# Quantised feed-forward: four buffers on its way down, token extremes taken in the attention, weights quantised in the first feed-forward

## The edit

It moves three pieces of work. The weights of the quantised feed-forward are loaded with those of the first feed-forward (`l0_ffn`) and quantised there, on GpSimd beside the chunks, then turned and copied at that stage's end. The extremes of the tokens are taken by two reductions for each tile in the projected attention. The way down has four product buffers (the halves of `work1` and `work2`), four buffers for the rounded product (in `xT`) and four PSUM banks in place of two of each, and VectorE multiplies two steps ahead in place of one. Cut to its core:

```diff
@@ -805,10 +805,16 @@
     s3 = sb("s3", [P, P])
     srcs = [(w1, "l0f_w1"), (w2, "l0f_w2"), (h1, "l0f_h1"), (h2, "l0f_h2"), (w3, "l0f_w3"), (s, "l0f_s"),
             (s3, "l0f_s3")]
+    BLOCK, NBL = 32, 9 * P // 32
+    lw, lq, big, inv = sb("lw", [P, 9 * P]), sb("lq", [P, 9 * P]), sb("big", [P, NBL]), sb("inv", [P, NBL])
+    srcs += [(lw, "l1f_w")]
...
+                pe.wait_ge(lq_step, 5)
+                for n in range(9):
+                    last = pe.transpose(m.B[n // 8][:, n % 8 * P:n % 8 * P + P], lq[:, n * P:n * P + P], m.ident[:])
+                last.then_inc(lq_turned, 1)
...
+                act.wait_ge(lq_turned, 1)
+                act.copy(m.l1f_wT[:, 0:8].rearrange("p n k -> p (n k)"), m.B[0][:])
+                act.copy(m.l1f_wT[:, 8], m.B[1][:, 0:P])
...
+            @block.gpsimd
+            def _(pool):
+                pool.wait_ge(blocks_scaled, 1)
+                pool.tensor_tensor(blocks(lq), blocks(lw), spread_heads(inv[:], BLOCK), ALU.mult).then_inc(lq_step, 1)
+                pool.wait_ge(lq_step, 1)
+                pool.tensor_scalar(lq[:], lq[:], 7.0, -8.0, ALU.min, ALU.max).then_inc(lq_step, 1)
+                pool.wait_ge(lq_step, 2)
+                pool.tensor_scalar(lq[:], lq[:], ROUND, None, ALU.add).then_inc(lq_step, 1)
+                pool.wait_ge(lq_step, 3)
+                pool.tensor_scalar(lq[:], lq[:], -ROUND, None, ALU.add).then_inc(lq_step, 1)
+                pool.wait_ge(lq_step, 4)
+                pool.tensor_tensor(blocks(lq), blocks(lq), spread_heads(big[:], BLOCK), ALU.mult).then_inc(lq_step, 1)
...
+                dve.tensor_reduce(big[:], blocks(lw), AX, ALU.max, apply_absolute_value=True).then_inc(blocks_found, 1)
                 dve.tensor_scalar(s3[:], s3[:], m.tanh_g[:, 4:5], None, ALU.mult).then_inc(scaled, 1)
+                dve.wait_ge(blocks_found, 1)
+                dve.tensor_scalar(big[:], big[:], 1.0 / 7.0, 1e-12, ALU.mult, ALU.max).then_inc(blocks_found, 1)
+                dve.wait_ge(blocks_found, 2)
+                dve.reciprocal(inv[:], big[:]).then_inc(blocks_scaled, 1)
...
+                    if projected:
+                        for n, op in ((0, ALU.max), (1, ALU.min)):
+                            dve.tensor_reduce(m.ends[:, n, bass.ds(t, 1)], m.X[:, t, :], AX, op)
...
-    wT = sb("wT", [P, 3 * F, P])
+    wT = m.l1f_wT
...
-    ends = sb("ends", [P, 2, NT])
+    ends = m.ends
...
-    prod, oq = halves(work1), halves(work2)
     prod4 = halves(work1) + halves(work2)
     hin = [xT[:, j * FC:(j + 1) * FC] for j in range(4)]
+    oq = hin
+    down_banks = [m.A_all[:, j * CH:(j + 1) * CH] for j in range(4)]
...
-                dve.tensor_reduce(ends[:, 0], m.X[:], AX, ALU.max)
-                dve.wait_ge(loaded_w, 16)
-                then(dve.tensor_reduce(big, blocks(w), AX, ALU.max, apply_absolute_value=True))
-                then(dve.tensor_scalar(big, big, 1.0 / 7.0, 1e-12, ALU.mult, ALU.max))
-                dve.reciprocal(inv, big).then_inc(w_scaled, 1)
-                then(dve.tensor_reduce(ends[:, 1], m.X[:], AX, ALU.min))
...
-                dve.wait_ge(w_kept, 1)
...
                 def multiply(it, j):
-                    dve.wait_ge(rounded_o[j], past(it))
-                    c = it * 2 + j
-                    dve.tensor_tensor(prod[j], chunk_of(gateq, c), chunk_of(upq, c), ALU.mult)\
-                       .then_inc(producted[j], 1)
+                    c = it * 4 + j
+                    dve.wait_ge(rounded_o, done(it, j, 4))
+                    dve.tensor_tensor(prod4[j], chunk_of(gateq, c), chunk_of(upq, c), ALU.mult).then_inc(producted, 1)
 
                 def update(it, j):
-                    xs = m.X[:, bass.ds(it * 8 + 4 * j, TPC), :]
-                    dve.wait_ge(down[j], past(it + 1))
-                    dve.scalar_tensor_tensor(xs, m.A[j][:, 0:CH].rearrange("p (t w) -> p t w", t=TPC), col(OUT), xs,
-                                             ALU.mult, ALU.add).then_inc(added[j], 1)
+                    xs = m.X[:, bass.ds(it * 16 + 4 * j, TPC), :]
+                    dve.wait_ge(down, done(it, j))
+                    dve.scalar_tensor_tensor(xs, down_banks[j].rearrange("p (t w) -> p t w", t=TPC), col(OUT), xs,
+                                             ALU.mult, ALU.add).then_inc(added, 1)
 
                 def measure(it, j):
-                    dve.wait_ge(added[j], past(it + 1))
+                    dve.wait_ge(added, done(it, j))
                     for t in range(TPC):
-                        dve.bn_stats(m.S6[:, it * 8 + 4 * j + t, :], m.X[:, it * 8 + 4 * j + t, :])
+                        dve.bn_stats(m.S6[:, it * 16 + 4 * j + t, :], m.X[:, it * 16 + 4 * j + t, :])
 
                 def step_o(it, j):
-                    at(it, j, 1, multiply, CHUNK_PAIRS)
-                    at(it, j, -1, update, CHUNK_PAIRS)
-                    at(it, j, -2, measure, CHUNK_PAIRS)
-
-                steps(dve, step_o, CHUNK_PAIRS)
-
-            @block.gpsimd
-            def _(pool):
-                blocks = lambda x: x.rearrange("p (n k) -> p n k", k=BLOCK)
-                pool.wait_ge(w_scaled, 1)
-                pool.tensor_tensor(blocks(q), blocks(w), spread_heads(inv, BLOCK), ALU.mult).then_inc(w_clipped, 1)
-                pool.wait_ge(w_clipped, 1)
-                pool.tensor_scalar(q, q, 7.0, -8.0, ALU.min, ALU.max).then_inc(w_clipped, 1)
-                pool.wait_ge(w_rounded, 2)
-                pool.tensor_tensor(blocks(q), blocks(q), spread_heads(big, BLOCK), ALU.mult).then_inc(w_made, 1)
+                    at4(it, j, 2, multiply, QCH)
+                    at4(it, j, -1, update, QCH)
+                    at4(it, j, -2, measure, QCH)
+
+                steps4(dve, step_o, QCH)
...
-                act.wait_ge(w_clipped, 2)
-                act.activation(q, q, ACT.Identity, bias=rnd[:]).then_inc(w_rounded, 1)
-                act.wait_ge(w_rounded, 1)
-                act.activation(q, q, ACT.Identity, bias=unrnd[:]).then_inc(w_rounded, 1)
-                act.wait_ge(w_turned, 1)
-                act.copy(wT[:].rearrange("p n k -> p (n k)"), m.A_all[:, 0:3 * F * P]).then_inc(w_kept, 1)
...
                 def round_o(it, j):
-                    act.wait_ge(producted[j], past(it + 1))
-                    act.wait_ge(down[j], past(it))
-                    act.activation(oq[j], prod[j], ACT.Identity, scale=col(O_F), bias=rnd[:]).then_inc(rounded_o[j], 1)
+                    act.wait_ge(producted, done(it, j))
+                    act.wait_ge(down, done(it, j, 4))
+                    act.activation(oq[j], prod4[j], ACT.Identity, scale=col(O_F), bias=rnd[:]).then_inc(rounded_o, 1)
 
                 def unround_o(it, j):
-                    act.wait_ge(rounded_o[j], past(it + 1))
-                    act.activation(oq[j], oq[j], ACT.Identity, bias=unrnd[:]).then_inc(unrounded_o[j], 1)
+                    act.wait_ge(rounded_o, done(it, j))
+                    act.activation(oq[j], oq[j], ACT.Identity, bias=unrnd[:]).then_inc(unrounded_o, 1)
 
                 def step_o(it, j):
-                    at(it, j, 1, round_o, CHUNK_PAIRS)
-                    at(it, j, 0, unround_o, CHUNK_PAIRS)
-
-                steps(act, step_o, CHUNK_PAIRS)
+                    at4(it, j, 1, round_o, QCH)
+                    at4(it, j, 0, unround_o, QCH)
+
+                steps4(act, step_o, QCH)
...
-                pe.wait_ge(w_made, 1)
-                for n in range(3 * F):
-                    last = pe.transpose(m.A_all[:, n * P:n * P + P], q[:, n * P:n * P + P], m.ident[:])
-                last.then_inc(w_turned, 1)
...
                 def contract(it, j):
-                    pe.wait_ge(unrounded_o[j], past(it + 1))
-                    pe.wait_ge(added[j], past(it))
+                    pe.wait_ge(unrounded_o, done(it, j))
+                    pe.wait_ge(added, done(it, j, 4))
                     for t in range(TPC):
                         for o in range(F):
-                            last = pe.matmul(m.A[j][:, t * P:t * P + P], oq[j][:, o * CH + t * P:o * CH + t * P + P],
+                            last = pe.matmul(down_banks[j][:, t * P:t * P + P],
+                                             oq[j][:, o * CH + t * P:o * CH + t * P + P],
                                              wT[:, 2 * F + o], start=(o == 0), stop=(o == F - 1))
-                    last.then_inc(down[j], 1)
+                    last.then_inc(down, 1)
 
                 def step_o(it, j):
-                    at(it, j, 0, contract, CHUNK_PAIRS)
-
-                steps(pe, step_o, CHUNK_PAIRS)
+                    at4(it, j, 0, contract, QCH)
+
+                steps4(pe, step_o, QCH)
```

More of the change, by code:

```diff
@@ L807, in l0_ffn @@
             (s3, "l0f_s3")]
+    BLOCK, NBL = 32, 9 * P // 32
+    lw, lq, big, inv = sb("lw", [P, 9 * P]), sb("lq", [P, 9 * P]), sb("big", [P, NBL]), sb("inv", [P, NBL])
+    srcs += [(lw, "l1f_w")]
+    blocks = lambda x: x[:].rearrange("p (n k) -> p n k", k=BLOCK)
```

(26 more changed lines are left out.)

## The program it belongs to

```python
def act_qdq(x):
    qmax = 2.0 ** (ACT_BITS - 1) - 1.0
    scale = jnp.maximum(jnp.max(jnp.abs(x)) / qmax, 1e-12)
    return jnp.clip(jnp.round(x / scale), -qmax - 1.0, qmax) * scale
...
def lpbq_dequant(w):
    O, I = w.shape
    qmax = 2.0 ** (W_BITS - 1) - 1.0
    wb = w.reshape(O, I // BLOCK, BLOCK)
    s = jnp.maximum(jnp.max(jnp.abs(wb), axis=-1, keepdims=True) / qmax, 1e-12)
    wq = jnp.clip(jnp.round(wb / s), -qmax - 1.0, qmax) * s
    return wq.reshape(O, I)
x = act_qdq(x)
up = act_qdq(x @ lpbq_dequant(w_up).T)
gate = act_qdq(x @ lpbq_dequant(w_gate).T)
...
gate = act_qdq(gate * sig)
o = act_qdq(gate * up)
return o @ lpbq_dequant(w_down).T
```

## Baseline

| What | us |
|---|---|
| median of 3 runs (4012.78 to 4019.44) | 4015.04 |
| the profiled execution, its own time | 4015.35 |
| its span | 4013.3 |
| PE busy | 3349.7 (83%) |
| DVE busy | 2453.3 (61%) |
| ACT busy | 1688.9 (42%) |
| POOL busy | 1160.2 (29%) |

### Its profile

The page is one execution under the profiler, slowest core; times in us unless marked ns, Lnnn a source line. Parts: engine busy times, 40 slices in busy tenths (PEclk is TensorE's granted clock), DMA queues, the critical chain, the costliest instruction groups (busy, mean ns, idle before and its releaser), DMA issues. The chain is left out here.

```text
span 4013.3 us, 89633 instructions
## 1 busy us (share of the span) xinstructions
PE 3349.7 (83%) x31371; PEld 2158.5 (54%) x31371; DVE 2453.3 (61%) x5071; ACT 1688.9 (42%) x3145; POOL 1160.2 (29%) x1452
## 2 busy tenths in 40 slices
PE   3787999998888694469985998579999788999976
PEld 1454454444666442456673665346666455666644
DVE  7665111112677779558867676867777446777755
ACT  1233222222677346345531222446666225666522
POOL 1662000000222100024420000257677106767610
PEclk8676999999899897679977998989999899999988
DMA  4211000000000005011100001200000110000011
GB/s 135 52 43 39 0 0 0 0 0 7 13 13 12 7 32 220 0 29 45 45 25 1 0 0 40 68 25 9 9 8 5 29 30 14 9 8 9 4 34 55
DMA packets 163474, 107.77 MB, mean 27 GB/s; under 512 B 91390, under 2 KB 151980, under 8 KB 162348
## 3 DMA queue, kind: packets, MB, share of 16 engines
q1 hardware_dynamic: 161788, 104.02, 8.9%
q10 hardware_dynamic: 1584, 2.44, 0.2%
HBM read 68.52 MB, written 16.78 MB: 21 GB/s over the span
## 5 line engine op out<-in xcount | busy, mean ns | idle before, releaser
L2265 POOL TENSOR_TENSOR la_turned<-la_turned,la_sines 128x1024 f32<-128x1024 f32 x128 | 301.5, 2356 | 141.9 <-DVE la_sines L2191 141.9
L877 DVE TENSOR_TENSOR l0f_y<-A,l0f_s 128x512 f32<-128x512 f32 x16 | 11.1, 692 | 463.4 <-PE A L844 463.4
L2259 POOL TENSOR_TENSOR la_scaled<-la_turned,la_rlen 128x1024 f32<-128x1024 f32 x128 | 243.5, 1902 | 16.9 <-POOL la_rlen L2252 13.5
L1144 POOL COPY l1x_vd<-half 128x16 f32<-128x16 f32 x8 | 1.2, 211 | 649.6 <-POOLq L48 649.6
L2161 ACT ACTIVATE la_sq<-A 128x1024 f32<-128x1024 f32 x128 | 131.2, 1025 | 107.4 <-PE A L2311 83.0
L2183 DVE TENSOR_TENSOR la_turned<-A,la_cos 128x1024 f32<-128x1024 f32 x128 | 155.7, 1216 | 28.7 <-ACT la_sq L2161 14.4
L2145 ACT ACTIVATE la_prob<-la_prob 128x512 f32<-128x512 f32 x128 | 80.7, 630 | 204.2 <-DVE la_prob L2204 204.2
L2196 DVE TENSOR_REDUCE la_length<-la_sq 128x16 f32<-128x1024 f32 x128 | 155.2, 1212 | 0.0
L2499 ACT ACTIVATE gg_gate<-B,gg_b 128x512 f32<-128x512 f32 (+1 forms) x96 | 65.9, 686 | 211.5 <-PE B L2525 211.5
L2201 DVE TENSOR_REDUCE la_top<-B 128x8 f32<-128x512 f32 x128 | 88.6, 692 | 108.4 <-PE B L2324 108.4
L2331 PE MATMUL B<-la_wo,la_oT 128*128 128x128 f32 x1024 | 149.2, 289 | 2.7 <-ACT la_oT L2141 2.7
(11 more groups left out here) (444 smaller groups left out, 9176.2 us busy)
## 6 DMA issues: line engine op xcount, KB each, us to landing
l1f_spill<-l1f_work SPq DMA_DIRECT2D x16, 768.0 KB, 3.2
l1f_xT<-l1f_spill SPq DMA_DIRECT2D x16, 768.0 KB, 6.0
l2x_ctx<-in_ctx SPq DMA_DIRECT2D x128, 64.0 KB, 2.2
memory_vd<-vd SPq DMA_DIRECT2D x64, 68.0 KB
X<-in_x SPq DMA_DIRECT2D x4, 1024.0 KB, 6.6
gates_rows<-in_ctx_rows SPq DMA_DIRECT2D x16, 256.0 KB, 2.8
memory_ctxT<-in_ctxT SPq DMA_DIRECT2D x64, 64.0 KB, 1.9
l1x_ctxT<-in_ctxT SPq DMA_DIRECT2D x64, 64.0 KB
```

Source lines behind the costliest of these rows:

```text
L2259: pool.tensor_tensor(by_head(scaled), by_head(turned), spread_heads(rlen[j % 2][:], W3), ALU.mult)\
L2265: pool.tensor_tensor(turned[j % 2][:], turned[j % 2][:], sines[j % 2][:], ALU.add)\
```

## Forecast, written ahead of the run

No engine limits the way down but a closed ring; opened, PE sets the pace. From 4015 us, less 60 (way down) and 20.5 (stage start), plus 1 (reductions) and 1.5 (weights): 3937 us, range 3926 to 3955.

## Timing with the edit

Change in run time: -2.4%.

The changed kernel takes 3920.3 us (median of four runs, 3918.5 to 3923.9) against 4015.5 us of the kernel before: a ratio of 0.9763, 95% interval 0.9746 to 0.9780, 95 us less. The profiled execution has a span of 3916.6 us against 4013.3 us. Of the kernels further down, one of the four executions with ScalarE's order alone had a lower granted clock throughout (0.869 in place of 0.913) and took 4095.7 us; it is left out of that kernel's median and ratio.

A forecast was written before the change was run, and what follows sets the result against it.

The forecast's parts named there:

- the wait for the contraction: Way down: the next rounding waits for PE's contraction, 4.80 us idle; with four buffers it waits three chunks back.
- the pace after the ring opens: Way down: PE sets the pace, 3.7 us a chunk with gaps; fifteen intervals save 4.3 us each, 64.
- a cold start: Way down: about 4 us taken off the 64 us saved, leaving 60.
- The start of the stage: Start of the quantised feed-forward: scaling, one maximum and its spreading stay at about 3.5 us, 20.5 us go.
- The reductions in the attention: Attention: two reductions per tile, 0.58 us together, fit into VectorE's 1.04 us idle; 1 us counted for the last tiles.
- The weights' tail in the first feed-forward: End of the first feed-forward: turning and copying the weights adds 1.5 us; load and rounding run beside other work.
- The way in which the kernel could have become slower: Way down gains nothing, reductions add 37 us on the attention's tile paths: 4033 us; chance of slower 0.03.

The follow-up runs named there:

- ScalarE's order alone: Kernel before, two buffers kept, with unround_o of a chunk issued ahead of round_o of the next in the way down: 3949.9 us, ratio 0.9839.
- the places alone: Kernel before with the tiles of turned weights and extremes resident from the start, no work moved or added: 4014.9 us, ratio 1.0002.

## Afterwards

### Why the prediction was right and wrong

The forecast was 3937 us with a range of 3926 to 3955 us; measured were 3920.3 us, faster as forecast and below the range. By the two traces 96.7 us went where 78 were forecast: 10.5 us more in the way down and 9.9 us in the attention, while 4.5 us came back in the passes between them.

The main cause of the outcome is the way down, the last pass of the quantised feed-forward. With its four buffers put in alone the kernel went from 4016.2 to 3946.2 us, 70.0 of the 95 us. What had held the pass was a closed ring through ScalarE: the unrounding of a chunk stood in ScalarE's queue behind the rounding of the next chunk, and that rounding waited for the contraction of the chunk before. A chunk took 8.0 us, about the sum of rounding (1.67), unrounding (1.56) and contraction (4.57), while no engine was busy more than 61% of the time. With two buffers and only these two ScalarE instructions exchanged, the pass took 60.4 us, as short as with four buffers (60.8 us alone, 61.4 us in the changed kernel). So the ring was closed by the order and the two buffers together, and changing either one opens it. The forecast named the wait for the contraction and was right that more buffers open the ring; it held ScalarE's order for a way in which the ring might stay closed with four buffers, and did not see that the order alone could open it with two.

The step that failed is the pace after the ring opens. The forecast took PE as the limit, 3.7 us a chunk, by scaling its busy 4.9 us from the window's mean granted clock of 0.71 to 0.95, and took off 4 us for a cold start: 60 us gained. The pace is 3.18 us and VectorE sets it (34.2 us busy of 35.0, 3.1 a chunk, near the 3.0 that the forecast gave it); PE needs 2.94 us at a granted clock of 1.00. The pass gained 70.5 us in place of 60. The mean of 0.71 was the wrong clock to scale from, because it takes PE's waits in with its work. Windows of the kernel before, a contraction, the wait behind it, the next contraction and the wait behind that (us, then PE, weight loads, DVE, ACT and POOL busy with their instructions, granted clock, DMA share, GB/s):

```profile
1641.37:1646.86 5.49, 5.48 (x24) 5.19 (x24) 0.00 (x0) 0.00 (x0) 0.00 (x0) 0.50 0.00 0
```

```profile
1646.86:1650.16 3.30, 0.00 (x1) 0.01 (x1) 3.11 (x6) 3.13 (x2) 0.00 (x0) 0.90 0.00 0
```

```profile
1650.16:1654.73 4.57, 4.57 (x24) 4.37 (x24) 0.08 (x1) 0.00 (x0) 0.00 (x0) 0.63 0.01 4
```

```profile
1654.73:1658.01 3.28, 0.00 (x0) 0.00 (x1) 3.12 (x6) 3.13 (x2) 0.00 (x0) 0.96 0.00 0
```

While PE contracted, the granted clock was 0.50 to 0.65 (twelve contractions of the pass); while it waited for ScalarE, 0.82 to 0.98. So the upper level fell mostly on the waits. Scaled from 0.58, the mean over those contractions, the 4.9 us come to 2.8 us at 1.00, against 2.94 us measured.

The clock rose as the gaps went. In the pass before, PE waited 3.3 us of every 8 for ScalarE; after, the waits are 0.2 to 0.7 us and the clock stays at 1.00 from 1615 us on. So the ring cost twice, by the wait and by the clock: at the upper level the same closed chain would have taken about 6.2 us a chunk (1.67, 1.56 and 2.94), an estimate from these rows. The Trainium skill, page "TensorE: Matmul & The Clock Gate", section "What's actually happening", gives two levels, 1.2 and 2.4 GHz, with activity releasing the upper one. The trace agrees on the levels: 0.50 is the lower one and 1.00 the upper one, and 0.63 or 0.71 a mix of the two over a stretch.

The start of the stage was right: 20.5 us forecast, 20.9 us measured (from the header to the first normalisation, 27.1 us before and 6.3 after). The kernel did not keep all of it, as the passes below show.

The reductions in the attention were forecast to fit into VectorE's 1.04 us of waiting, with 1 us of cost. Put in alone they changed the time by a factor of 1.0003 (0.9994 to 1.0012): right for the attention and for the total, but in their trace a later pass is longer, as told below. The weights' tail in the first feed-forward was counted with 1.5 us; turning and copying take 2.4 us there (982.5 to 984.9 us), but the copies end 0.5 us before VectorE's own tail does and cost nothing.

A second term was missing: the attention became 9.9 us shorter, and the forecast had put nothing there but the cost of the reductions. Not the reductions do that, but the move of the weights: alone it took 10.7 us off (4014.2 to 4003.5 us), of which 3.2 us lie at the start of the quantised feed-forward and about 7.5 us are left for the attention; in its traced execution the attention was 11.1 us shorter. The attention's loop handles four tiles at a turn. In the three programs with the weights moved, its trace has two tile intervals (from one tile's exponentials to the next's) of 6.7 us or more after its first tiles, in the five without seven or eight. Each is 1.6 to 1.8 us longer than the usual interval at a loop turn, with PE's matmuls almost twice as long and the granted clock at 0.50 in the one looked at. The places of the tiles are not the reason (ratio 1.0002 with the places alone). How the weights' work in an earlier stage keeps the clock up is open.

Against the forecast, 4.5 us came back in the passes up to the way down, 3.2 us of them in the second pass. Its start shows a clock drop behind a global maximum; its first four PE records, timeline of the kernel before:

```profile
1468.26 1.98 PE L1978 MATMUL A<-l1f_xT,l1f_wT 128*128 x4
```

of the kernel after:

```profile
1438.88 3.78 PE L1977 MATMUL A<-l1f_xT,l1f_wT 128*128 x4
```

and of the kernel before with the reductions alone:

```profile
1467.01 3.78 PE L1981 MATMUL A<-l1f_xT,l1f_wT 128*128 x4
```

3.78 us at a granted clock of 0.50 in place of 1.98 us at 1.00, although PE's waits just ahead of them are the same in all three (1.57 and 0.62 us). The two kernels with reductions in the attention have it in their traces, and their passes take 260.9 and 261.0 us; the six without have neither (1.98 us, and 256.3 to 257.1 us). So the price goes with the reductions, which the forecast counted with 1 us in the attention and with nothing in later stages. The kernel's time fits that: with the extremes taken at the start of the stage again, the changed kernel took 3933.0 us, only about 13 us more than 3920.3, though the start itself is 17.7 us longer. These are single traces, and how reductions in an earlier stage could lower the clock there is open.

The way in which the kernel could have become slower was that ScalarE's order keeps the ring closed and that the reductions fall on each tile's path. Neither happened: the pass with four buffers fell from 131.8 to 61.4 us with ScalarE's order as it was, and the attention with the reductions alone took 353.4 us against 356.5.

### What to carry to other kernels

When no engine of a pipelined pass is busy throughout, add up one item's chain; if the sum is the item's time, the ring is closed, and the cheapest question is whether an engine holds a ready instruction behind one that waits, as ScalarE did here. Exchanging two lines gave here what doubling three sets of buffers gave. And when a waiting engine is to become a busy one, size it from a stretch in which it ran at the upper clock, then compare it with every other engine's busy time: the next limit was VectorE at 3.1 us, not PE. A mean clock over work and waits does not tell the clock of the work: here 0.71 against 0.58.

### What the runs showed of the hardware

Work moved in one stage changed the clock in another: with nothing altered in the attention itself but the weights quantised in the stage before it, its granted clock between 1100 and 1300 us went from 0.95 to 0.98 and the stage from 356.5 to 345.4 us. The drops come where the loop turns over and each costs about 1.7 us; this kernel gained some 0.2% in a stage that was not touched. Likewise, two reductions for each tile of the attention went with a granted clock of 0.50 in place of 1.00 at the start of a pass of the next stage, and 4.4 us there. In the way down the granted clock was 0.50 to 0.65 while PE worked and 0.82 to 0.98 while it waited, 3.3 us at a time; with waits of 0.2 to 0.7 us it stayed at 1.00.
